# One matmul of 128 columns in place of two of 64 when a row tile's high part weighs V

## The chip, the cores and the metric

The kernel runs on one core of one Trainium2 chip. The metric is the device time of one execution in microseconds (us), as the median over runs.

## What is computed

`x` has 2048 rows of 256 elements; `adj` is a sparse 2048 x 2048 matrix of zeros and ones. Two graph layers follow each other, each with a residual and a layer norm ahead of it. The first, which matters here, is attention with 8 heads of 64 elements under the mask `adj`; the second multiplies with the normalised `adj`.

```python
h = relu(layernorm(x))
q, k, v = (einsum('nd,hdk->hnk', h, W) for W in (Wqs, Wks, Wvs))
scores = einsum('hqk,hmk->hqm', q, k) * kd ** -0.5
scores = scores + 0.01 * eye - 1e16 * (1 - maximum(adj, eye))
x = x + einsum('hqm,hmk,hko->qo', softmax(scores), v, Wo)
h = relu(layernorm(x))
x = x + (dis[:, None] * adj * dis[None, :] @ h) @ W.T + b      # dis = (adj.sum(1) + eps) ** -0.5
```

## The kernel before

Each product of float32 numbers is made of three products of float16 parts: high with high, high with low, low with high. The engines run queues of their own, written out by hand in one order each, and meet by semaphores.

The attention of a head is made in two ways at once. Of the 2048 queries the first 1024 are **row tiles** (8 tiles of 128 queries, `NR`): their scores stand with queries on partitions, so that the softmax's maximum and sum run along a row, and the probabilities are turned by DMA transposes before they weigh V. The other 1024 are **columns**, in two blocks of 512 (`NCB`): their scores are made with keys on partitions, and the probabilities weigh V as they are.

The loop runs over 8 heads x 16 steps (`ST`), 128 steps. In every step TensorE makes scores of two key tiles for a column block (`scores`, L1278 to L1280), weighs the step before the last (`weigh`, L1301 to L1305), and fills buffers `aux_ps` with the jobs of the step: half a row tile's scores (`row`, L1205 to L1209), half a column tile's scores for its maximum (`max`, L1191), and per head two projections (`proj`, L1172) and V (`value`, L1180). There are two `aux_ps` buffers, so a job may be filled when the job two before it is drained. Rows are started in even steps and weighed seven steps later, in odd steps (`TO_WEIGH`), by `weigh_row`.

VectorE drains the jobs: `max` by L897, `row` by L914 (masked scores to SBUF, with the maximum), `proj` by L876 and L878, whose parts L851 to L853 copy into place. In every second step it also makes the low part of the column probabilities (L1087); in the other steps POOL does that (L615). POOL makes the rows' low parts as well (L586, two halves). ScalarE makes the exponentials (L729 columns, L657 rows) and high parts (L733, L666). SyncE issues all DMAs.

The bank `acc_ps` that the column block of the moment doesn't use takes the sum of the row tile. `weigh_row(r)` waits until the row before it is kept (`row_kept`); `weigh` waits for all rows weighed so far where a new column block begins. `keep_row` runs on VectorE at the end of the step that weighs the row (in the last head at the start of the next one): it divides the sum by the row's sum of exponentials. `link` and `settle` are a semaphore increment and a wait for it, which order two dependent VectorE operations. `row_kept` is read by TensorE, by SyncE where a head's results are stored, and by VectorE in the last head.

V stands in `values[:, par, t, :]` as 64 columns low part, 64 columns high part and a column of ones, so the two parts of a key tile lie beside each other.

Of the kernel before, what the change touches and what calls it, by code (L numbers as in the profile page):

```python
# [52 lines left out]
def adj_preln_kernel(nc, x, adj, Wks, Wqs, Wvs, Wo, W1, b1, out):  # L53
# [3 lines left out]
    ALU = mybir.AluOpType  # L57
# [3 lines left out]
    H, _, KD = Wqs.shape  # L61
    P = 128
    NT = N // P
# [48 lines left out]
    def weigh_step(r):  # L112

        return ROW_STEP[r] + TO_WEIGH + LATER.get(r, 0)
# [47 lines left out]
    with ctx:  # L162
        def sb(name, shape, dt):
            return ctx.enter_context(nc.sbuf_tensor(name, shape, dt))

        def pb(name, shape, dt):
            return ctx.enter_context(nc.psum_tensor(name, shape, dt))

        def sem(name):
            return ctx.enter_context(nc.semaphore(name))  # L170
# [8 lines left out]
        values = sb("values", [P, 2, NT, VW], fp16)  # L179
# [18 lines left out]
        row_rec = sb("row_rec", [P, 1], fp32)  # L198
# [28 lines left out]
        def turned_hi(r):  # L227
            first = 12288 + 2048 * (r % 2)
            return work[:, first:first + 1024].bitcast(fp16).rearrange("p (t q) -> p t q", q=P)

        def turned_lo(r):
            first = 13312 + 2048 * (r % 2)
            return work[:, first:first + 1024].bitcast(fp16).rearrange("p (t q) -> p t q", q=P)
# [57 lines left out]
        def last_out(t, tiles):  # L291

            k = OUT_ORDER.index(t)
            return (kept_first if k < 8 else kept_last)[:, k % 8:k % 8 + tiles, OLD:HK]
# [9 lines left out]
        acc_ps = pb("acc_ps", [P, 2, QB], fp32)  # L304
# [7 lines left out]
        def row_bank(g):  # L312

            p, s = min(g // ST, H - 1), g - ST * min(g // ST, H - 1)
            block = min(NCB * p + (s - LAG) // MP, NCB * H - 1) if s >= LAG else NCB * p - 1
            return (1 - block % 2 if block >= 0 else 1), block
# [9 lines left out]
        def group_ps(g):  # L326

            return (scores_flat, flat(aux_ps[0]), flat(aux_ps[1]), flat(acc_ps))[g]
# [9 lines left out]
        def out_row(n): return AGG_ORDER[n // TB] * TB + n % TB  # L338
# [56 lines left out]
        row_kept = sem("row_kept")  # L395
# [361 lines left out]
        def _(dve):  # L757
            v = nc.vector
            chain = {"n": 0}

            def link(ins):

                chain["n"] += 1
                return ins.then_inc(order_dve, 1)

            def settle():

                dve.wait_ge(order_dve, chain["n"])
# [19 lines left out]
            for half in range(2):  # L788
# [6 lines left out]
                for t in range(half * NT // 2, (half + 1) * NT // 2):  # L795
# [6 lines left out]
                                       op0=ALU.mult, op1=ALU.mult).then_inc(rstd_ready, 1)  # L802
# [14 lines left out]
            for g in range(2 * KT):  # L817
                half, t = g // KT, g % KT
# [106 lines left out]
            def keep_row(r):  # L925

                h, t = r // NR, r % NR
                bank, _ = row_bank(weigh_step(r))
                dve.wait_ge(row_weighed, r + 1)
                if 1 <= h < H - 1:  # L930
                    dve.wait_ge(head_stored[t // TB], 16 * h)
                if r == RT - NR // 2:
                    dve.wait_ge(resident_stored, 16 * len(RESIDENT))
                dst = head_out[:, t, :] if h < H - 1 else last_out(t, 1)[:, 0, :]
                link(v.reciprocal(row_rec[:, :], row_sum[:, t:t + 1]))
                settle()
                v.tensor_scalar(dst, acc_ps[:, bank, 0:KD], row_rec[:, 0:1], None, ALU.mult).then_inc(row_kept, 1)  # L937

            dve.wait_ge(consts, NC)

# [148 lines left out]
            for h in range(H):  # L1089
                last = h == H - 1  # L1090
                for s in range(LAST_STEPS if last else ST):
                    n = ST * h + s
                    jobs = JOBS_AT[n] if s < ST else []
                    for r in kept_at(n) if last else ():
                        keep_row(r)
# [14 lines left out]
                    for r in kept_at(n) if not last else ():  # L1110
                        keep_row(r)
# [24 lines left out]
            for n in range(NT):  # L1136
                t = out_row(n)
                dve.wait_ge(y_done, n + 1)
                v.scalar_tensor_tensor(out=x2[:, t, :], in0=y_ps(n), scalar=dis[:, t:t + 1],
                                       in1=x2[:, t, :], op0=ALU.mult, op1=ALU.add).then_inc(y_ready, 1)  # L1140

        @block.tensor
        def _(pe):
            m = nc.tensor
            pe.wait_ge(consts, NC)

            for g in range(2 * KT):
                half, t = g // KT, g % KT
                if t == 0:
                    pe.wait_ge(norm_done, half + 1)  # L1150
                for u in range(8):
                    last = m.transpose(group_ps(g)[:, u * P:(u + 1) * P], h_in[:, half * 8 + u, t * P:(t + 1) * P],
                                       id32[:, :])
# [78 lines left out]
            def weigh_row(r):  # L1232

                bank, col_block = row_bank(weigh_step(r))
                par = r // NR % 2
                pe.wait_ge(hi_turned[r % 2], 16 * (r // 2 + 1))
                for half in range(2):
                    pe.wait_ge(lo_turned[half][r % 2], 16 * (r // 2 + 1))
                if r >= 1:
                    pe.wait_ge(row_kept, r)  # L1240
                if col_block >= 1:
                    pe.wait_ge(acc_used, col_block)
                dst = acc_ps[:, bank, 0:KD]
                for t in range(NT):
                    m.matmul(dst, turned_hi(r)[:, t, :], values[:, par, t, KD:2 * KD], start=(t == 0), stop=False)  # L1245
                    m.matmul(dst, turned_hi(r)[:, t, :], values[:, par, t, 0:KD], start=False, stop=False)  # L1246
                    last = m.matmul(dst, turned_lo(r)[:, t, :], values[:, par, t, KD:2 * KD],  # L1247
                                    start=False, stop=(t == NT - 1))
                last.then_inc(row_weighed, 1)
                rows_weighed["n"] += 1  # L1250

# [115 lines left out]
            for h in range(H):  # L1367
                last_one = h == H - 1
                for s in range(LAST_STEPS if last_one else ST):
                    n = ST * h + s  # L1370
                    jobs = JOBS_AT[n] if s < ST else []
                    if s < ST:
                        scores(h, s, 0)
                    for one in jobs[0:1]:
                        fill(*one)
                    if s < ST:
                        scores(h, s, 1)
                    for r in weighed_at(n):
                        weigh_row(r)
                    if last_one and out_index(s) is not None:  # L1380
                        transpose_heads(out_index(s))
                    for a in range(2):
                        if n >= LAG and n - LAG < H * ST:
                            weigh(n - LAG, a)
                        if a == 0:
                            for one in jobs[1:2]:
                                fill(*one)
                            if last_one and out_index(s - 1) is not None:
                                project_out(out_index(s - 1))
                    for one in jobs[2:]:  # L1390
                        fill(*one)
                    if last_one and s == OUT_STEP - 1:
                        transpose_w1()
                    if last_one and s in IN_LOOP:
                        group_into(*IN_LOOP[s])
# [66 lines left out]
```

## Time and profile before

| | us |
|---|---|
| median of 3 runs (820.24 to 821.58) | 821.56 |
| the profiled execution's own time | 817.28 |
| its span, from the first to the last instruction | 815.5 |
| TensorE matmul busy in it | 729.8 (89%), 9486 instructions |
| TensorE weight load busy (overlaps the matmuls) | 468.0 (57%), 9572 |
| VectorE busy | 640.5 (79%), 1212 |
| ScalarE busy | 593.0 (73%), 558 |
| POOL busy | 460.0 (56%), 233 |
| the 64 rows' matmuls L1245, L1246, L1247 | 1024 of each |

In the profile PE is TensorE's matmul, PEld its weight load, DVE VectorE, ACT ScalarE, POOL GpSimd, SP SyncE. Times are in us from the span's start. Matmuls are pipelined, and their ends are modelled: what a matmul costs in a stream is read from one start to the next, not from its duration. Idle time in square brackets is the engine's idle time just before the instruction, with what ended it. The loop over heads fills about 88 to 690 us; the output and the second layer follow.

### The profile page before, as it was taken

The page shows a single profiled execution, that of the slowest core. Times are in us where ns is not written, and L with a number is a line of the kernel's source. Part 1 is how long each engine was busy: PE and PEld are TensorE (multiplying, and loading weights), DVE is VectorE, ACT ScalarE, POOL GpSimd, SP SyncE. Part 2 cuts the span into 40 slices and gives each one's busy share as a digit, 9 for nine tenths or more (in the row PEclk, how much of TensorE's full clock was granted, in tenths as well). Part 3 has the DMA queues.
Part 4 walks back from the last instruction along what each step waited for, and adds up shares of the span by engine and source line. Part 5 has one row for each costly group of instructions (what it writes and reads, how often), then busy time and mean ns, then how long its engine had stood idle before and what let it go on. Part 6 is the DMA issues. An engine that isn't in the chain of part 4 may idle for free.

```text
span 815.5 us, 22579 instructions
## 1 busy us (share of the span) xinstructions
PE 729.8 (89%) x9486; PEld 468.0 (57%) x9572; DVE 640.5 (79%) x1212; ACT 593.0 (73%) x558; POOL 460.0 (56%) x233
## 2 busy tenths in 40 slices
PE   2557789999999999999999999999999987788998
PEld 1333357565655666576556566755565655655456
DVE  7797888888789888988888788889888868665602
ACT  5876688888877888788788878888888989245110
POOL 1110566767666766686666767676767788534100
PEclk9879999999999999999999999999999989899999
DMA  9997889999989999999999999999999999890002
GB/s 277 386 421 280 254 174 188 212 188 216 205 188 193 217 205 195 202 205 208 209 190 208 205 197 199 203 207 190 244 209 209 217 216 194 178 187 21 1 27 78
DMA packets 335557, 163.10 MB, mean 200 GB/s; under 512 B 308960, under 2 KB 318048, under 8 KB 333408
## 3 DMA queue, kind: packets, MB, share of 16 engines
q1 hardware_dynamic: 335456, 161.65, 90.6%
q8 instruction: 76, 1.25, 0.6%
q14 instruction: 25, 0.20, 0.1%
HBM read 70.65 MB, written 14.16 MB: 104 GB/s over the span
## 4 chain that ended last, share of the span: by engine, by line
PE 59%; DVE 20%; issue 6%; DMA 5%; ACT 3%; POOL 3%; SPq 3%; DVEq 0%; ACTq 0%; POOLq 0%
DVE work L914 6%; PE aux_ps L1191 5%; PE aux_ps L1172 5%; PE aux_ps L1205 5%; DMA work<-work 4%; PE scores_ps L1278 4%; PE scores_ps L1279 4%; PE aux_ps L1209 4%; PE aux_ps L1347 3%; DVE aux_ps L897 3%; PE acc_ps L1247 3%; PE acc_ps L1245 3%; PE acc_ps L1246 3%; POOL work L586 3%; PE scores_ps L1280 3%
## 5 line engine op out<-in xcount | busy, mean ns | idle before, releaser
L586 POOL TENSOR_TENSOR work<-work 128x1024 f16<-128x1024 f32 x128 | 272.8, 2150 | 47.9 <-DMA work<-work 39.1
L615 POOL TENSOR_TENSOR work<-work 128x1024 f16<-128x1024 f32 x64 | 148.6, 2322 | 142.0 <-ACT work L733 141.9
L729 ACT ACTIVATE work<-scores_ps 128x1024 f32<-128x1024 f32 x128 | 130.3, 1018 | 98.1 <-PE scores_ps L1280 88.6
L897 DVE CUSTOM_DVE_ANT_0 aux_ps<-aux_ps,masks 128x1024 f32<-128x1024 f32 x120 | 146.7, 1233 | 44.8 <-PE aux_ps L1191 44.5
L914 DVE CUSTOM_DVE_ANT_0 work<-aux_ps,masks 128x1024 f32<-128x1024 f32 x128 | 155.9, 1218 | 19.6 <-POOL work L586 10.6
L733 ACT ACTIVATE work<-work 128x1024 f16<-128x1024 f32 x128 | 135.3, 1057 | 11.6
L657 ACT ACTIVATE work<-work,row_shift 128x2048 f32<-128x2048 f32 x64 | 127.1, 1987 | 0.0
L1301 PE MATMUL acc_ps<-values,work 128*128 128x65 f16 x1024 | 120.5, 193 | 5.2 <-DVE work L1087 3.6
L666 ACT ACTIVATE work<-work 128x2048 f16<-128x2048 f32 x64 | 121.2, 1894 | 0.0
L1305 PE MATMUL acc_ps<-values,work 128*128 128x65 f16 x1024 | 120.9, 196 | 0.0
L1303 PE MATMUL acc_ps<-values,work 128*128 128x64 f16 x1024 | 120.2, 193 | 0.0
L1301 PEld LDWEIGHTS acc_ps<-values,work 128*128 128x128 f16 x1024 | 97.3, 99 | 30.0 <-DVE work L1087 4.2
L1303 PEld LDWEIGHTS acc_ps<-values,work 128*128 128x128 f16 x1024 | 96.1, 97 | 21.0 <-issue 0.5
L1245 PE MATMUL acc_ps<-values,work 128*128 128x64 f16 x1024 | 101.2, 192 | 5.2 <-DVE masks L937 5.2
L1205 PE MATMUL aux_ps<-packs 128*128 128x512 f16 x256 | 98.0, 383 | 8.1 <-DVE cmax L897 4.8
L1245 PEld LDWEIGHTS acc_ps<-values,work 128*128 128x128 f16 x1024 | 95.0, 99 | 13.0 <-issue 5.7
L1191 PE MATMUL aux_ps<-packs 128*128 128x512 f16 x256 | 78.4, 388 | 26.8 <-DVE row_max L914 11.5
L1247 PE MATMUL acc_ps<-values,work 128*128 128x64 f16 x1024 | 101.5, 195 | 0.0
L1246 PE MATMUL acc_ps<-values,work 128*128 128x64 f16 x1024 | 101.3, 194 | 0.0
L1278 PE MATMUL scores_ps<-packs 128*128 128x512 f16 x256 | 97.5, 381 | 1.4 <-ACT mask_T L650 0.8
L1246 PEld LDWEIGHTS acc_ps<-values,work 128*128 128x128 f16 x1024 | 94.3, 97 | 7.3
L1209 PE MATMUL aux_ps<-packs 65*128 65x512 f16 x256 | 98.1, 383 | 0.0
(167 smaller groups left out, 1384.8 us busy)
## 6 DMA issues: line engine op xcount, KB each, us to landing
masks<-mask_rows SPq DMA_DIRECT2D x83, 512.0 KB, 4.4
work<-in_adj_dram SPq DMA_DIRECT2D x16, 1024.0 KB, 9.4
mask_rows<-packs SPq DMA_DIRECT2D x8, 512.0 KB, 6.8
mask_rows<-masks SPq DMA_DIRECT2D x8, 512.0 KB, 6.6
packs<-split_lo SPq DMA_DIRECT2D x28, 128.0 KB, 2.6
heads_kept<-head_out SPq DMA_DIRECT2D x28, 128.0 KB, 4.3
work<-work SPq DMA_TRANSPOSE x192, 4.4
work<-in_x_dram SPq DMA_DIRECT2D x4, 512.0 KB, 5.4
```

Of the source, the lines that this page charges most:

```text
L586: g_.tensor_tensor(row_lo_sb[:, cols], row_prob(r)[:, cols], row_hi_sb(r)[:, cols], ALU.subtract).then_inc(row_lo, 1)
L615: g_.tensor_tensor(prob_lo(n), prob(s), prob_hi(n), ALU.subtract).then_inc(lo_pool, 1)
L729: a.activation(prob(s), scores_flat, ACT.Exp).then_inc(exp_done, 1)
L733: a.activation(prob_hi(n), prob(s), ACT.Copy).then_inc(hi_done, 1)
L897: v.tensor_tensor_reduce(out=aux_flat(n), in0=aux_flat(n), in1=rows[:, half * HALF:(half + 1) * HALF], scale=1.0, scalar=-3e38, op0=ALU.ad ...
L914: v.tensor_tensor_reduce(out=row_prob(r)[:, cols], in0=aux_flat(n), in1=mask_rows("row", h, t)[:, cols], scale=1.0, scalar=-3e38, op0=ALU. ...
L1205: m.matmul(ps[:, c, :], qA(par)[:, q:q + P], kA(par)[:, k0:k0 + QB], start=True, stop=False)
L1209: last = m.matmul(ps[:, c, :], qB(par)[0:65, q:q + P], kB(par)[0:65, k0:k0 + QB], start=False, stop=True)
L1245: m.matmul(dst, turned_hi(r)[:, t, :], values[:, par, t, KD:2 * KD], start=(t == 0), stop=False)
L1246: m.matmul(dst, turned_hi(r)[:, t, :], values[:, par, t, 0:KD], start=False, stop=False)
L1301: m.matmul(acc(b)[:, u, 0:KD + 1], prob_hi(n)[:, cols], values[:, par, t, KD:VW], start=(t == 0 and u == 0), stop=False, skip_group_check= ...
L1303: m.matmul(acc(b)[:, u, 0:KD], prob_hi(n)[:, cols], values[:, par, t, 0:KD], start=False, stop=False, skip_group_check=True)
```

## The change

In `weigh_row` a key tile had three matmuls into the same 64 columns: turned high part with V's high part, turned high part with V's low part, turned low part with V's high part. Now the turned high part meets both parts of V in one matmul of 128 columns, into 128 columns of the bank; the turned low part with V's high part goes on the upper 64. In `keep_row` VectorE scales the lower half into its place, waits for that, and adds the scaled upper half to it.

```diff
-                v.tensor_scalar(dst, acc_ps[:, bank, 0:KD], row_rec[:, 0:1], None, ALU.mult).then_inc(row_kept, 1)
+                link(v.tensor_scalar(dst, acc_ps[:, bank, 0:KD], row_rec[:, 0:1], None, ALU.mult))
+                settle()
+                v.scalar_tensor_tensor(out=dst, in0=acc_ps[:, bank, KD:2 * KD], scalar=row_rec[:, 0:1], in1=dst,
+                                       op0=ALU.mult, op1=ALU.add).then_inc(row_kept, 1)
...
-                dst = acc_ps[:, bank, 0:KD]
+                both, high = acc_ps[:, bank, 0:2 * KD], acc_ps[:, bank, KD:2 * KD]
                 for t in range(NT):
-                    m.matmul(dst, turned_hi(r)[:, t, :], values[:, par, t, KD:2 * KD], start=(t == 0), stop=False)
-                    m.matmul(dst, turned_hi(r)[:, t, :], values[:, par, t, 0:KD], start=False, stop=False)
-                    last = m.matmul(dst, turned_lo(r)[:, t, :], values[:, par, t, KD:2 * KD],
-                                    start=False, stop=(t == NT - 1))
+                    m.matmul(both, turned_hi(r)[:, t, :], values[:, par, t, 0:2 * KD], start=(t == 0), stop=False,
+                             skip_group_check=True)
+                    last = m.matmul(high, turned_lo(r)[:, t, :], values[:, par, t, KD:2 * KD],
+                                    start=False, stop=(t == NT - 1), skip_group_check=True)
```

## Rows read from the trace of the kernel before

**Rows 1.** Windows table: length, busy time (instructions) of PE, PEld, DVE, ACT, POOL, clock, DMA.
```profile
260.00:340.00 80.00, 77.35 (x1128) 49.66 (x1136) 68.76 (x122) 66.37 (x60) 54.37 (x26) 1.00 0.98 198
```

**Rows 2.** Waits of 88 to 690 us: who waited for whom, total us, times, longest.
```profile
DVE aux_ps L897 <- PE aux_ps L1191: 44.5, 44, 1.6
...
PE aux_ps L1191 <- DVE row_max L914: 11.5, 15, 1.7
```

**Rows 3.** Timeline of TensorE: start, us, line; a 128-column matmul, one row's first matmul, what follows.
```profile
300.03 0.22 PE L1207 MATMUL aux_ps<-eps_id,mask_id 128*128 128x128 bf16 x1
300.08 0.38 PE L1209 MATMUL aux_ps<-packs 65*128 65x512 f16 x1
...
305.17 0.19 PE L1245 MATMUL acc_ps<-values,work 128*128 128x64 f16 x1
...
306.62 0.19 PE L1301 MATMUL acc_ps<-values,work 128*128 128x65 f16 x1
```

**Rows 4.** Timeline of VectorE and TensorE at slot 1 of head 3.
```profile
357.71 0.15 DVE L935 RECIPROCAL row_rec<-row_sum 128x1 f32<-128x1 f32 x1
357.90 0.28 DVE L937 TENSOR_SCALAR head_out<-acc_ps,row_rec 128x64 f32<-128x64 f32 x1
358.10 1.22 DVE L914 CUSTOM_DVE_ANT_0 work<-aux_ps,masks 128x1024 f32<-128x1024 f32 x1
...
358.41 0.19 PE L1301 MATMUL acc_ps<-values,work 128*128 128x65 f16 x1
```

**Rows 5.** Line L1139 of the output: duration in ns, least, median, most.
```profile
L1139 DVE SCALAR_TENSOR_TENSOR packs<-scores_ps,dis,packs x8: 483/484/484, 786.2 to 811.2; 128x256 f32<-128x256 f32 x8
```

**Rows 6.** Timeline of VectorE: slot 3 and slot 4 of head 3, slot 3 of head 1.
```profile
376.81 0.28 DVE L937 TENSOR_SCALAR head_out<-acc_ps,row_rec 128x64 f32<-128x64 f32 x1
377.16 1.22 DVE L914 CUSTOM_DVE_ANT_0 work<-aux_ps,masks 128x1024 f32<-128x1024 f32 x1
...
386.23 1.23 DVE L914 CUSTOM_DVE_ANT_0 work<-aux_ps,masks 128x1024 f32<-128x1024 f32 x1 [0.32 <-PE aux_ps L1209]
...
223.57 1.23 DVE L914 CUSTOM_DVE_ANT_0 work<-aux_ps,masks 128x1024 f32<-128x1024 f32 x1 [1.09 <-POOL work L586]
```

**Rows 7.** Timeline around slots 5 and 6 of head 3: VectorE, then POOL, then TensorE.
```profile
395.07 1.23 DVE L897 CUSTOM_DVE_ANT_0 aux_ps<-aux_ps,masks 128x1024 f32<-128x1024 f32 x1 [0.30 <-PE aux_ps L1191]
...
396.96 0.28 DVE L937 TENSOR_SCALAR head_out<-acc_ps,row_rec 128x64 f32<-128x64 f32 x1
...
399.75 1.22 DVE L1087 TENSOR_TENSOR work<-work 128x1024 f16<-128x1024 f32 x1
...
402.27 1.23 DVE L897 CUSTOM_DVE_ANT_0 aux_ps<-aux_ps,masks 128x1024 f32<-128x1024 f32 x1
...
406.42 1.23 DVE L876 TENSOR_SCALAR split_hi<-aux_ps 128x1024 f16<-128x1024 f32 x1 [1.33 <-PE aux_ps L1172]
...
399.92 3.05 POOL L615 TENSOR_TENSOR work<-work 128x1024 f16<-128x1024 f32 x1 [3.67 <-ACT work L733]
...
403.62 0.61 PE L1172 MATMUL aux_ps<-hT,wqk 128*128 128x512 f16 x2
```

**Rows 8.** Timeline of TensorE after slot 7 of head 3.
```profile
420.93 0.60 PE L1191 MATMUL aux_ps<-packs 128*128 128x512 f16 x2 [0.77 <-DVE row_max L914]
```

**Rows 9.** Timeline of POOL at slot 5 of heads 0 and 5, first and last of six.
```profile
168.43 3.05 POOL L615 TENSOR_TENSOR work<-work 128x1024 f16<-128x1024 f32 x1 [2.71 <-ACT work L733]
...
554.82 3.05 POOL L615 TENSOR_TENSOR work<-work 128x1024 f16<-128x1024 f32 x1 [2.85 <-ACT work L733]
```

**Rows 10.** Timeline of VectorE and POOL at the start of the loop.
```profile
88.03 3.15 DVE L1087 TENSOR_TENSOR work<-work 128x1024 f16<-128x1024 f32 x1
...
87.98 2.13 POOL L615 TENSOR_TENSOR work<-work 128x1024 f16<-128x1024 f32 x1 [2.28 <-ACT work L733]
```

**Rows 11.** Timeline of TensorE at the last two rows' first matmuls.
```profile
702.77 0.21 PE L1245 MATMUL acc_ps<-values,work 128*128 128x64 f16 x1 [3.95 <-DVE masks L937]
...
711.38 0.19 PE L1245 MATMUL acc_ps<-values,work 128*128 128x64 f16 x1 [1.21 <-DVE masks L937]
```

## The prediction

> **What bounds the kernel now.** I read the windows table first, for one stretch in the middle of the loop over heads: of 80 us TensorE is busy 77.35 and VectorE 68.76, at the full granted clock [rows 1]. So TensorE leads and VectorE follows closely, and each number must be asked of both. Then the waits: VectorE waits for TensorE before L897 (44 times, 44.5 us), but TensorE also waits for VectorE before L1191 (15 times, 11.5 us) [rows 2]. The lead therefore changes hands inside every head. The timeline tells where, and it repeats from head to head. Below, "slot i" is row tile i of a head (row 8h+i); slots 0 to 4 are weighed in steps 7 to 15 of their head, slots 5 to 7 in steps 1, 3 and 5 of the next.
>
> **TensorE: what is removed.** 64 rows x 16 key tiles lose one of three pairs of weight load and matmul, but no column: 64+64+64 before, 128+64 after. One row's 48 matmuls take from 305.17 to 306.62, 1.45 us, or 91 ns a tile, 30 ns for 64 columns [rows 3]. The nearest row for 128 columns, with weights of its own, is L1207: the next matmul starts 0.05 us later (55 ns in the finer numbers of 64 such rows, estimated from 300.03 to 300.08) [rows 3]. So a tile becomes 55 + 30 = 85 to 88 ns, and a row saves 16 x 3 to 6 ns, 0.05 to 0.09 us; I take 0.05, since the columns stay. The change is thus small on the engine that it relieves: at most 64 x 0.09 = 6 us if every row were on the path.
>
> The Trainium skill (TensorE: Matmul & The Clock Gate, Back-to-back issue gap) states a sustained 81 ns for a load and matmul of 128 columns, which speaks against the change. By it a tile would take 81 + 30 = 111 ns, and 1024 tiles 20 us more than now, an estimate from that page. The L1207 row, with its own load, contradicts it here; what it would give is a rival below.
>
> **VectorE: what is added.** keep_row becomes reciprocal, multiply, a wait for the multiply, and a second operation on the other 64 columns. Now the operation behind the multiply starts 0.20 us after it (357.90 to 358.10), before its 0.28 us have ended [rows 4]. Behind a wait it can't: the reciprocal of 0.15 us holds the multiply until 0.19 [rows 4], so a wait costs the length and 0.04. The new operation starts 0.28 + 0.04 = 0.32 us after the multiply, and the next one 0.20 after that, as now: +0.32 us a row, 64 x 0.32 = 20.5 us of VectorE. Bounds: 0.20 if the wait cost nothing; 0.52 if the second operation took the 0.48 us of L1139, which has the same operands on 256 columns [rows 5]. I take 0.32, since 64 columns is the multiply's own size. What matters is which slots hide it.
>
> **Slots 0, 2, 4 and 6: hidden.** Behind keep_row VectorE waits for TensorE anyway: slot 4 has 0.32 us of idle time before L914 [rows 6], and 0.08 more, since the next operation could start before the multiply ends; slot 6 has 1.33 us of idle time before L876 [rows 7]. Cost 0; without that cover 0.32 each.
>
> **Slot 3.** L914 starts 0.35 us after the multiply [rows 6], so 0.15 hides and 0.17 reaches TensorE at its next wait for row_max. Four heads are like this. In heads 1 and 4 (and 6) L914 waits for POOL's L586 instead, 1.09 us in head 1 [rows 6]: hidden. 4 x 0.17 = 0.7.
>
> **Slot 7.** From slot 6's L876 VectorE has no idle time until TensorE waits for row_max at 420.93 [rows 8]; keep_row lies inside. 6 heads x 0.32 = 1.9.
>
> **Slot 1.** TensorE's next column block waits for row_kept: L1301 starts at 358.41, the multiply ends at 358.18 [rows 4]. About 0.06 of the 0.23 is the handover, so 0.17 hides and 0.15 is a new wait, in front of everything that TensorE still has in the step. Eight such places (slot 1 of heads 0 to 6, slot 5 of head 6): 1.2.
>
> **Slot 5: the term that decides.** VectorE is led by TensorE at L897 (its last idle time), then runs without a pause through keep_row (396.96) and L914 to L1087 at 399.75. POOL's L615 comes at 399.92, released by ScalarE's L733, which hangs on scores that TensorE made before any of this; keep_row doesn't move it. L615 takes 3.05 us: VectorE was 0.17 ahead, and POOL stood until it was done [rows 7]. The six heads 0 to 5 have the same pair; first and last of POOL's rows are at 168.43 and 554.82 [rows 9]. With +0.32 L1087 comes at 400.07, 0.15 behind POOL. The other order is in the trace: at 87.98 POOL is ahead by 0.05, its L615 takes 2.13 us, and L1087 3.15: it ends at 91.18, 1.07 after POOL [rows 10]. So L1087 would end at 399.92 + 2.13 + 1.07 = 403.12 and not at 400.97: +2.15. The two L914/L897 behind it move by as much. TensorE's L1172 at 403.62 needs the buffer that the L897 of 402.27 gives back (that one and its accumulator read end just then), so L1172 moves by 2.15, and L876 at 406.42 waits for L1172 [rows 7]: nothing hides it, and the 1.33 us of idle time before L876 moves along. 6 x 2.15 = 12.9.
>
> That two SBUF inputs of VectorE and a reading POOL exclude each other, and that the first to start keeps the port for its whole instruction, is what the Trainium skill says too (SBUF — State Buffer, Who interferes with whom).
>
> **The last head.** Rows wait for POOL and transposing DMAs there, so most of it hides. But the weighing of the last two rows waits for the row before to be kept (702.77, idle 3.95; 711.38, idle 1.21) [rows 11]: 2 x 0.32 = 0.6.
>
> **The sum.** +12.9 + 1.9 + 1.2 + 0.7 + 0.6 = 17.3. TensorE's saving counts where it leads: slots 0 to 6 in heads 0 to 6, 49 x 0.05 = -2.4 (slot 7 and the last head not). The two rows where POOL leads may swallow some of a delay: between 0 and 1.4 (1.09 less 0.32, and somewhat less in head 4), I take 0.7. Together +14.2. The profiled execution took 817.28 (span 815.5), so 831.5 by its own time; the median of the runs is 821.56, 4.3 above it, and the same difference gives 835.8, which I forecast. About 0.2% (1.6 us) is what a measurement of this kernel can tell from no change.
>
> **The rivals.**
> - POOL doesn't overtake: if the second operation follows in less than 0.17 more (its lower bound is 0.20), or L615 comes later by as much, slot 5 costs 0.32 and not 2.15, and the sum falls by 6 x 1.83 = 11.0 to +3.2: 824.8. For it speaks only the margin of 0.15. Chance 0.18.
> - The new operation is itself held by POOL, because it reads SBUF (dst) and a scalar from SBUF. In slots 3 and 7 POOL is in the middle of L586; about 1.1 us more in some twelve rows, +13: 849. Against it: L914 reads one SBUF operand at the same time and is never stretched. Chance 0.05.
> - Hidden after all: if the chain through POOL and the transposes sets the loop, as it does in parts of the last two heads, VectorE's additions land in slack and only the tail's 0.6 is left, 822. Against it: VectorE waits for POOL in few rows, and TensorE for VectorE in every head. Chance 0.06.
> - Faster: the row matmuls are bound by their number, not by columns. Then 128 columns cost the 30 ns of 64, a tile 60 instead of 91, a row 0.5 us less, and 49 rows 24 us less against the 17.3: 814. It decides from a tile below 91 - 17.3/(49 x 16) = 69 ns. Against it: 55 ns at L1207 and 0.22 us for 512 columns. Chance 0.04.
> - The weight load in front of a wide matmul shows. Ahead of L1207 stand 512 columns that hide it; here stand 64, 30 ns. If a whole spacing of 30 ns is added, a tile takes 115 ns, a row 0.4 us more, 49 rows 19 us on top of the 17.3: 858. Against it: the 64-column matmuls now hide a load of the same size every 30 ns. Chance 0.02. The page's 81 ns, 111 a tile, lies in this direction.
>
> **How the numbers follow.** The forecast, 835.8, has 0.65. The range reaches from the first rival (824.8, less 0.8 if the two rows led by POOL swallow the whole 1.4) to the forecast with nothing swallowed, no saving and some longer collisions (+3.5): 824 to 839.5; outside stay the others and the tails, about 0.2. Slower: 0.65 + 0.18 + 0.05 + 0.02 = 0.90; same 0.06; faster 0.04.
>
> **What would show it.** One line of three of the row's loads and matmuls is gone (1024 of each), and one row's weighing goes from 1.45 to about 1.40 us. keep_row: multiply to second operation 0.32. Slot 5: POOL's L615 at 2.13 instead of 3.05, L1087 at about 3.0 instead of 1.22, in six heads, and TensorE standing before L1191 and L1172 there, some 2 us. Slot 1: a short wait at L1301 for keep_row. Slots 0, 2, 4: shorter idle time and no other change. If L615 is still 3.05, the slot 5 term was wrong; if a row's weighing takes less than 1.2 us, the TensorE term.

## Result and profile after

The changed kernel takes 835.15 us (median of 4 runs, 834.47 to 835.73) where the kernel before took 820.9 (4 runs, 816.86 to 821.58): a ratio of 1.0194 (95% interval 1.0152 to 1.0236), 14.25 us more. Its profiled execution took 834.47 us with a span of 832.6, against 817.28 and 815.5, so these two traces lie 17.1 us apart. Lines behind L936 have moved by three: the low part L1087 is now L1090, L1172 is L1175, L1191 is L1194, L1301 is L1304; keep_row is L935 (reciprocal), L937 (multiply) and the new L939; the row's two matmuls are L1248 (128 columns) and L1250 (64).

From the page: busy times, the chain by engine, and the groups of the lines that the change touches.

```profile
PE 731.9 (88%) x8462; PEld 465.6 (56%) x8548; DVE 667.8 (80%) x1276; ACT 593.5 (71%) x558; POOL 464.5 (56%) x233
...
PE 50%; DVE 29%; issue 7%; DMA 4%; SPq 4%; POOL 3%; ACT 3%; DVEq 0%; POOLq 0%; ACTq 0%
...
L1194 PE MATMUL aux_ps<-packs 128*128 128x512 f16 x256 | 79.5, 393 | 34.2 <-DVE row_max L914 19.4
...
L1248 PE MATMUL acc_ps<-values,work 128*128 128x128 f16 x1024 | 99.6, 222 | 5.0 <-DVE masks L939 5.0
L1090 DVE TENSOR_TENSOR work<-work 128x1024 f16<-128x1024 f32 x64 | 99.7, 1557 | 0.0
...
L1250 PE MATMUL acc_ps<-values,work 128*128 128x64 f16 x1024 | 98.0, 193 | 0.0
```

TensorE has 1024 matmuls and 1024 loads less (9486 and 9572 before), but its matmuls' busy time isn't smaller (731.9 us, before 729.8): the columns are the same. VectorE is 27.3 us busier than before (640.5). Of that, 64 new operations of 0.28 us are 18. Most of the rest is in one line that the change doesn't touch: L1090 now takes 1557 ns on average (1398 before).

The waits of 88 to 700 us (who waited for whom, total, times, longest):

```profile
DVE aux_ps L897 <- PE aux_ps L1194: 44.2, 44, 3.9
...
PE aux_ps L1194 <- DVE row_max L914: 19.4, 22, 1.8
...
ACT work L729 <- DVE work L1090: 14.5, 9, 2.5
...
DVE work L914 <- POOL work L586: 8.8, 6, 4.3
```

VectorE still waits for TensorE 44 times; TensorE waits for VectorE at this place 22 times and 19.4 us instead of 15 times and 11.5 [rows 2]. ScalarE's exponentials wait 14.5 us for the low part L1090, before 3.4 us for L1087. The lead changes hands as before; where VectorE has it, TensorE now waits longer. Where that is, the timeline tells. First one row's weighing, then slots 1, 5 and 7 of head 3 (start, duration, engine, line; the engines follow each other within a slot).

```profile
301.55 0.22 PE L1248 MATMUL acc_ps<-values,work 128*128 128x128 f16 x1
301.60 0.19 PE L1250 MATMUL acc_ps<-values,work 128*128 128x64 f16 x1
301.63 0.22 PE L1248 MATMUL acc_ps<-values,work 128*128 128x128 f16 x1
...
302.94 0.19 PE L1304 MATMUL acc_ps<-values,work 128*128 128x65 f16 x1
...
366.05 0.28 DVE L937 TENSOR_SCALAR head_out<-acc_ps,row_rec 128x64 f32<-128x64 f32 x1
366.37 0.28 DVE L939 SCALAR_TENSOR_TENSOR head_out<-acc_ps,row_rec,head_out 128x64 f32<-128x64 f32 x1
...
366.35 0.38 PE L1283 MATMUL scores_ps<-mask_T,mask_id 128*128 128x512 bf16 x1
366.80 0.19 PE L1304 MATMUL acc_ps<-values,work 128*128 128x65 f16 x1
...
410.07 0.28 DVE L937 TENSOR_SCALAR head_out<-acc_ps,row_rec 128x64 f32<-128x64 f32 x1
410.39 0.28 DVE L939 SCALAR_TENSOR_TENSOR head_out<-acc_ps,row_rec,head_out 128x64 f32<-128x64 f32 x1
...
413.18 3.07 DVE L1090 TENSOR_TENSOR work<-work 128x1024 f16<-128x1024 f32 x1
...
421.70 1.23 DVE L876 TENSOR_SCALAR split_hi<-aux_ps 128x1024 f16<-128x1024 f32 x1 [1.01 <-PE aux_ps L1175]
...
413.04 2.13 POOL L615 TENSOR_TENSOR work<-work 128x1024 f16<-128x1024 f32 x1 [4.43 <-ACT work L733]
...
416.31 0.20 PE L1304 MATMUL acc_ps<-values,work 128*128 128x65 f16 x1 [0.33 <-DVE work L1090]
...
417.45 0.60 PE L1194 MATMUL aux_ps<-packs 128*128 128x512 f16 x2 [0.60 <-DVE row_max L914]
...
418.90 2.76 PE L1175 MATMUL aux_ps<-hT,wqk 128*128 128x512 f16 x12 [0.47 <-DVE cmax L897]
...
436.51 0.60 PE L1194 MATMUL aux_ps<-packs 128*128 128x512 f16 x2 [1.09 <-DVE row_max L914]
```

- **The row's weighing** goes from 301.55 to 302.94: 1.39 us where it was 1.45 [rows 3]. Over the 64 rows the medians are 1.451 and 1.396; from a wide matmul to the narrow one are 59 ns, back to the next wide one 29.
- **Slot 1**: L939 starts 0.32 after the multiply. TensorE's next column block starts 0.45 after its last scores (366.35 to 366.80), where it started 0.22 after them before: a wait of 0.23.
- **Slot 5**: before, L1087 started 0.17 ahead of POOL's L615 and took 1.22, and POOL took 3.05 [rows 7]. Now POOL starts at 413.04, 0.14 ahead, and takes 2.13; L1090 takes 3.07. From the multiply to the projection are 8.83 us (410.07 to 418.90), before 6.66 (396.96 to 403.62) [rows 7]: 2.17 more. TensorE loses it in parts: against the trace of before 0.23 at L1304 for keep_row, as in slot 1, 0.44 at L1304 for the low part itself, 0.84 at L1194 and 0.62 at L1175. All six heads have this pair, with POOL 0.14 to 0.15 ahead and L1090 at 3.06 to 3.07 us.
- **Slot 6**: the idle time before L876 is 1.01 instead of 1.33 [rows 7]. The 0.32 of keep_row are hidden there.
- **Slot 7**: TensorE waits 1.09 us for row_max at L1194, before 0.77 [rows 8]: 0.32 more.

### The profile page after: what moved, and what is told of

Its sections match the earlier page's. It is cut to its first block, busy times and chain, and to the rows that moved or that the text cites. A ratio compares the mean times of both kernels' runs of the same rounds, so it can differ in the third digit from the quotient of the medians.

```text
span 832.6 us, 20595 instructions
## 1 busy us (share of the span) xinstructions
PE 731.9 (88%) x8462; PEld 465.6 (56%) x8548; DVE 667.8 (80%) x1276; ACT 593.5 (71%) x558; POOL 464.5 (56%) x233
## 4 chain that ended last, share of the span: by engine, by line
PE 50%; DVE 29%; issue 7%; DMA 4%; SPq 4%; POOL 3%; ACT 3%; DVEq 0%; POOLq 0%; ACTq 0%
DVE work L914 7%; PE aux_ps L1175 5%; DVE work L1090 5%; DVE aux_ps L897 5%; PE acc_ps L1248 5%; PE aux_ps L1194 5%; DMA work<-work 3%; PE aux_ps L1350 3%; PE aux_ps L1208 3%; PE scores_ps L1282 3%; PE scores_ps L1281 3%; PE aux_ps L1212 3%; POOL work L586 3%; PE acc_ps L1250 2%; PE aux_ps L1183 2%
## 5 line engine op out<-in xcount | busy, mean ns | idle before, releaser
L586 POOL TENSOR_TENSOR work<-work 128x1024 f16<-128x1024 f32 x128 | 278.8, 2197 | 48.2 <-DMA work<-work 39.3
L615 POOL TENSOR_TENSOR work<-work 128x1024 f16<-128x1024 f32 x64 | 147.3, 2301 | 156.5 <-ACT work L733 156.3
L897 DVE CUSTOM_DVE_ANT_0 aux_ps<-aux_ps,masks 128x1024 f32<-128x1024 f32 x120 | 146.6, 1234 | 44.4 <-PE aux_ps L1194 44.2
L914 DVE CUSTOM_DVE_ANT_0 work<-aux_ps,masks 128x1024 f32<-128x1024 f32 x128 | 155.9, 1218 | 10.9 <-POOL work L586 10.2
L1304 PE MATMUL acc_ps<-values,work 128*128 128x65 f16 x1024 | 121.3, 194 | 9.1 <-DVE work L1090 6.9
L1306 PE MATMUL acc_ps<-values,work 128*128 128x64 f16 x1024 | 121.1, 194 | 0.0
L1304 PEld LDWEIGHTS acc_ps<-values,work 128*128 128x128 f16 x1024 | 97.5, 99 | 38.5 <-DVE work L1090 8.6
L1194 PE MATMUL aux_ps<-packs 128*128 128x512 f16 x256 | 79.5, 393 | 34.2 <-DVE row_max L914 19.4
L1306 PEld LDWEIGHTS acc_ps<-values,work 128*128 128x128 f16 x1024 | 96.6, 97 | 20.5 <-issue 0.5
L1248 PE MATMUL acc_ps<-values,work 128*128 128x128 f16 x1024 | 99.6, 222 | 5.0 <-DVE masks L939 5.0
L1090 DVE TENSOR_TENSOR work<-work 128x1024 f16<-128x1024 f32 x64 | 99.7, 1557 | 0.0
L1248 PEld LDWEIGHTS acc_ps<-values,work 128*128 128x128 f16 x1024 | 92.2, 98 | 13.2 <-issue 6.0
L1250 PE MATMUL acc_ps<-values,work 128*128 128x64 f16 x1024 | 98.0, 193 | 0.0
L1282 PE MATMUL scores_ps<-packs 65*128 65x512 f16 x256 | 97.9, 382 | 0.0
```

Source lines behind the costliest of these rows:

```text
L586: g_.tensor_tensor(row_lo_sb[:, cols], row_prob(r)[:, cols], row_hi_sb(r)[:, cols], ALU.subtract).then_inc(row_lo, 1)
L615: g_.tensor_tensor(prob_lo(n), prob(s), prob_hi(n), ALU.subtract).then_inc(lo_pool, 1)
L897: v.tensor_tensor_reduce(out=aux_flat(n), in0=aux_flat(n), in1=rows[:, half * HALF:(half + 1) * HALF], scale=1.0, scalar=-3e38, op0=ALU.ad ...
L914: v.tensor_tensor_reduce(out=row_prob(r)[:, cols], in0=aux_flat(n), in1=mask_rows("row", h, t)[:, cols], scale=1.0, scalar=-3e38, op0=ALU. ...
L1090: v.tensor_tensor(prob_lo(n), prob(n), prob_hi(n), ALU.subtract).then_inc(lo_dve, 1)
L1248: m.matmul(both, turned_hi(r)[:, t, :], values[:, par, t, 0:2 * KD], start=(t == 0), stop=False, skip_group_check=True)
```

## The experiments

**One part at a time.** The first kernel is the kernel before with VectorE's new operation alone, on the same 64 columns; TensorE works as before.

```diff
-                v.tensor_scalar(dst, acc_ps[:, bank, 0:KD], row_rec[:, 0:1], None, ALU.mult).then_inc(row_kept, 1)
+                link(v.tensor_scalar(dst, acc_ps[:, bank, 0:KD], row_rec[:, 0:1], 0.0, ALU.mult, ALU.mult))
+                settle()
+                v.scalar_tensor_tensor(out=dst, in0=acc_ps[:, bank, 0:KD], scalar=row_rec[:, 0:1], in1=dst,
+                                       op0=ALU.mult, op1=ALU.add).then_inc(row_kept, 1)
```

> The kernel before, with the second VectorE operation alone: three matmuls of 64 columns as before, keep_row in two operations on the same 64 columns (the first is also multiplied by zero, so that the sum stays what it was). Theory (VectorE's 0.32 us a row, above all the order against POOL in slot 5): all of the loss and none of TensorE's saving, 14.3 + 2.4 = +16.7 us on the before, 837.6; POOL's L615 at 2.13 us in slot 5 of six heads and VectorE's L1087-line at 3.07. Rival (the matmul of 128 columns is what costs): within 2 us of the before.

Measured: 836.95 us against 819.46, ratio 1.0198 (1.0161 to 1.0235). The timeline at slot 5 of head 2, VectorE and POOL, shows the order of the changed kernel:

```profile
328.95 3.07 DVE L1090 TENSOR_TENSOR work<-work 128x1024 f16<-128x1024 f32 x1
...
328.81 2.13 POOL L615 TENSOR_TENSOR work<-work 128x1024 f16<-128x1024 f32 x1 [3.65 <-ACT work L733]
```

VectorE's part alone makes the whole loss; the 3 us by which it is more than the changed kernel's 14.25 lie within the intervals. The second kernel has the matmuls of the changed kernel, and keep_row as before on the upper half.

```diff
-                link(v.tensor_scalar(dst, acc_ps[:, bank, 0:KD], row_rec[:, 0:1], None, ALU.mult))
-                settle()
-                v.scalar_tensor_tensor(out=dst, in0=acc_ps[:, bank, KD:2 * KD], scalar=row_rec[:, 0:1], in1=dst,
-                                       op0=ALU.mult, op1=ALU.add).then_inc(row_kept, 1)
+                v.tensor_scalar(dst, acc_ps[:, bank, KD:2 * KD], row_rec[:, 0:1], None, ALU.mult).then_inc(row_kept, 1)
```

> The changed kernel with one operation in keep_row, as before the change, on the upper 64 columns; the product of the high part with V's low part is left out of the result. Theory: TensorE's saving alone, 49 rows x 0.05 us = -2.4 us on the before, 818.5, with slot 5 as in the kernel before (POOL's L615 3.05 us). Rival (the wide matmul costs): about +14, 835.

Measured: 820.92 against 819.46, ratio 1.0013 (0.9972 to 1.0054). The saving is too small to be told from no change; what the run shows is that the wide matmul doesn't cost the 14 us. In its trace the steps behind a row's weighing do gain 0.05 to 0.06 us each. The trace held something else: in two heads, 2 and 5, the pair of slot 5 stands in the turned order, at 2.2 us each. Here is slot 5 of head 2, POOL, then VectorE:

```profile
316.94 4.23 POOL L586 TENSOR_TENSOR work<-work 128x1024 f16<-128x1024 f32 x2 [2.63 <-DMA work<-work]
322.91 2.13 POOL L615 TENSOR_TENSOR work<-work 128x1024 f16<-128x1024 f32 x1 [1.74 <-ACT work L733]
...
320.26 1.19 DVE L851 COPY packs<-split_hi 64x1024 f16<-64x1024 f16 x1
...
323.51 2.62 DVE L1087 TENSOR_TENSOR work<-work 128x1024 f16<-128x1024 f32 x1
```

The transposes came late, so POOL's L586 ran until 321.17, and VectorE's copy L851 beside it took 1.19 us instead of 0.42. In the profile of before the same L586 ran from 316.02 to 320.26, and the copy came at 320.62, only 0.36 after it. The 0.77 us moved L1087 behind L615, and the order turned without keep_row. In head 5 it is the same, with a copy of 1.75 us. So the pair of slot 5 can turn without keep_row's added operation, when a transpose is late. That runs of the kernel before spread from 813 to 828 us may lie in part in such turns, which was not tried further.

**Is it slot 5?** Two kernels: the added operation of the first kernel in slot 5 alone (`if r % NR == 5`), and in all slots but that one (`!=`).

```diff
-                v.tensor_scalar(dst, acc_ps[:, bank, 0:KD], row_rec[:, 0:1], None, ALU.mult).then_inc(row_kept, 1)
+                if r % NR == 5:
+                    link(v.tensor_scalar(dst, acc_ps[:, bank, 0:KD], row_rec[:, 0:1], 0.0, ALU.mult, ALU.mult))
+                    settle()
+                    v.scalar_tensor_tensor(out=dst, in0=acc_ps[:, bank, 0:KD], scalar=row_rec[:, 0:1], in1=dst,
+                                           op0=ALU.mult, op1=ALU.add).then_inc(row_kept, 1)
+                else:
+                    v.tensor_scalar(dst, acc_ps[:, bank, 0:KD], row_rec[:, 0:1], None, ALU.mult).then_inc(row_kept, 1)
```

> The kernel before, with the second VectorE operation (its sum unchanged) in slot 5 alone, one row in eight. Theory (order against POOL): 6 x 2.15 us, about +13 on the before, 832; POOL's L615 2.13 us and VectorE's low part 3.07 us in slot 5 of heads 1 to 6 of the loop. Rival (VectorE's added time): 8 x 0.32 = at most +2.6, 822.

> The kernel before, with the second VectorE operation (its sum unchanged) in every slot but slot 5, seven rows in eight. Theory: slots 7, 1 and 3 and the last rows, 1.9 + 1.2 + 0.7 + 0.6 = +4.4 on the before, 824, and slot 5's L615 at 3.05 us as before. Rival (VectorE's added time): seven eighths of the 17 us, about +15, 834.

Measured: 835.35 against 821.27, ratio 1.0192 (1.0130 to 1.0253), with 8 of the 64 added operations; and 824.75, ratio 1.0055 (1.0023 to 1.0087), with 56. In the second the old order stands in all six heads, here in head 3 (VectorE, POOL; the low part is L1093 in this kernel):

```profile
404.07 1.22 DVE L1093 TENSOR_TENSOR work<-work 128x1024 f16<-128x1024 f32 x1
...
404.25 3.05 POOL L615 TENSOR_TENSOR work<-work 128x1024 f16<-128x1024 f32 x1 [3.76 <-ACT work L733]
```

By medians +14.1 and +3.5 make the +17.5 of the first kernel. The operation in slot 5 makes four fifths of the loss, the seven others together a fifth.

**Is it the order?** In the changed kernel keep_row of slot 5 is moved ahead of the second drain of maxima (L897). Nothing is left out; VectorE has idle time there, so its work behind it comes as early as in the kernel before. A second kernel moves every keep_row of heads 0 to 6 in the same way.

```diff
                     for one in jobs[0:1]:
                         drain(*one)
+                    for r in kept_at(n) if not last and s == 1 else ():
+                        keep_row(r)
...
-                    for r in kept_at(n) if not last else ():
+                    for r in kept_at(n) if not last and not (s == 1) else ():
                         keep_row(r)
```

> The changed kernel with keep_row of slot 5 alone moved ahead of the second max drain of its step, into idle time of VectorE; the same work, the same instructions. Theory (order against POOL in slot 5): 6 x 2.16 us come back, 835.2 - 13.0 = 822 us, POOL's L615 again about 3.05 in slot 5. Rival (VectorE's added time costs, wherever it lies): only what the idle time hides there comes back, 6 x 0.32, 833.2.

> The changed kernel with keep_row of every slot of heads 0 to 6 moved ahead of the second max drain of its step. Theory: slot 5 as in the run that moves it alone, and slots 1 and 3 hide too (1.2 + 0.7 us); slot 7 has no idle time there: about 820 us. Rival (VectorE's added time): about 830.

Measured: 825.56 against 819.46, ratio 1.0054 (1.0014 to 1.0095); all of them moved: 824.62, ratio 1.0046 (1.0015 to 1.0078). Slot 5 of head 3 in the first (VectorE, POOL):

```profile
406.20 1.22 DVE L1090 TENSOR_TENSOR work<-work 128x1024 f16<-128x1024 f32 x1
...
406.45 2.98 POOL L615 TENSOR_TENSOR work<-work 128x1024 f16<-128x1024 f32 x1 [3.82 <-ACT work L733]
```

VectorE is 0.25 ahead, with the same instructions as in the changed kernel. Six operations at another place give back 1.4% of 1.9%, 11.5 us, against 6 x (2.16 - 0.32) = 11.0 expected of the order alone. It holds in five of the six heads; in head 2 a late transpose turned it, as above. Both stayed above what was expected, beside the kernel before of the same chip by some 5 and 6 us; the turn in head 2 is 2.2 of that in either trace, and the rest stays open.

**Where does it turn?** First one and three operations of one column each behind keep_row of slot 5, in the kernel before.

```diff
                 v.tensor_scalar(dst, acc_ps[:, bank, 0:KD], row_rec[:, 0:1], None, ALU.mult).then_inc(row_kept, 1)
+                if r % NR == 5 and h < H - 1:
+                    for i in range(1):
+                        v.memset(diag_junk[:, i:i + 1], 0.0)
```

> The kernel before, with one memset of a single column on VectorE behind keep_row of slot 5 in heads 0 to 6, estimated at 0.06 to 0.1 us from the 0.08 us of the shortest VectorE rows. Theory: VectorE was 0.17 us ahead of POOL, so the order holds, and the cost is at most 6 x 0.1 = 0.6 us: 820, L615 still near 3.0 us in slot 5. Rival (any delay counts in proportion to the 2.15 us for 0.32): 6 x 0.5 = +3.

> The same with three such memsets, 0.18 to 0.3 us. Theory: more than the 0.17 us by which VectorE was ahead, so POOL goes first in six heads: 6 x 2.1 = +12.5, 832, L615 2.13 us and the low part about 3.1 us. Rival (in proportion): 6 x 1.5 = +9; the rival that there is no such threshold is told from the two runs together, 0 and +12.5 here, +3 and +9 there.

Measured: 822.74 and 820.93 against 821.27, ratios 1.0015 (0.9982 to 1.0048) and 1.0010 (0.9973 to 1.0047). Inconclusive: the small operations of 0.06 us ran in the 0.12 us that VectorE stands before L851 anyway, and L615 was still 0.17 and 0.15 behind in head 3. They moved the low part by some 0.02 us, so they tested nothing. (In head 0 of the second a copy stretched beside POOL's L586 left VectorE only 0.01 ahead, and the order still held.) The next kernel puts the delay where it can't hide, between the reciprocal and the multiply, linked, with one, two or three operations by head.

```diff
                 settle()
+                if t == 5:
+                    for i in range((1, 2, 1, 2, 1, 3, 0, 0)[h]):
+                        link(v.memset(diag_junk[:, i:i + 1], 0.0))
+                        settle()
```

> The kernel before, with linked one-column memsets ahead of the multiply in slot 5, each estimated at 0.10 us (0.06 in the runs with memsets behind it, and 0.04 for the wait): one in heads 0, 2 and 4, two in heads 1 and 3, three in head 5. Theory: below the 0.17 us by which VectorE is ahead nothing is lost but 0.1 us, above it the whole instruction of POOL: L615 near 3.0 us and the low part 1.22 us in heads 0, 2, 4; 2.13 and about 3.1 us in heads 1, 3, 5; 3 x 2.1 + 3 x 0.1 = +6.6 us on the before, 828. Rival (in proportion to the delay): all heads alike up to the delay, 1.0 us in all.

Measured: 827.99 against 818.57, ratio 1.0124 (1.0072 to 1.0176). Head 2 with one, head 3 with two (VectorE, POOL each; the low part is L1091 in this kernel):

```profile
324.73 1.22 DVE L1091 TENSOR_TENSOR work<-work 128x1024 f16<-128x1024 f32 x1
...
324.78 3.17 POOL L615 TENSOR_TENSOR work<-work 128x1024 f16<-128x1024 f32 x1 [3.06 <-ACT work L733]
...
401.70 3.13 DVE L1091 TENSOR_TENSOR work<-work 128x1024 f16<-128x1024 f32 x1
...
401.61 2.14 POOL L615 TENSOR_TENSOR work<-work 128x1024 f16<-128x1024 f32 x1 [3.66 <-ACT work L733]
```

One delay (heads 0, 2, 4) leaves VectorE 0.05 ahead and costs 0.12; two (heads 1, 3) put it 0.08 behind and cost 2.16; three (head 5) 0.21 behind, and the low part takes 3.00. Three cost 2.16 as well, and so did the two turned pairs above, 0.60 and 1.16 behind. The price is a step: in this range it doesn't depend on how far one comes too late, but on whether one does. By medians the run is 9.4 us above the kernel before, where 6.6 were expected; the six delays make 6.8 of it, and the rest stays open.

**Can the change be made to pay?** Two kernels are meant to take VectorE out of the race: keep_row moved as above, and the low parts of steps 1 and 3 of heads 0 to 6 given to POOL, before and after the change.

```diff
-    def pool_step(s):
-        return s % 2 == 0
+    def pool_step(n):
+        return n % ST % 2 == 0 or n // ST < H - 1 and n % ST in (1, 3)
```

> The kernel before, with keep_row ahead of the second max drain (heads 0 to 6) and with the column low parts of steps 1 and 3 (heads 0 to 6) on POOL, which stands idle there for about 3.5 us a step, in place of VectorE. Theory: the order against POOL at slot 5 no longer arises, and TensorE's waits for VectorE at slots 5, 6 and 7 (0.16, 0.15 + 0.71 and 0.93 us a head) shrink: 6 x 1.5 = -9 us on the before, 812. Rival (the chain of POOL and transposes sets the loop): POOL's 14 more instructions of 2.1 us cost, above 820.

> The changed kernel with the same two moves. Theory: as the run without the change, with TensorE's saving of about 2.4 us and the last rows' 0.6 us more: 810. If VectorE's second operation costs wherever it lies: 10 us or more above the run without the change.

Measured: 829.28 and 832.77 against 818.57, ratios 1.0118 (1.0081 to 1.0154) and 1.0159 (1.0110 to 1.0207). The theory failed, and the rival's time was right. The waits of 88 to 700 us of the first, then slot 5 of head 4 (VectorE, POOL):

```profile
PE aux_ps L1191 <- DVE row_max L914: 24.6, 19, 4.0
...
DVE work L914 <- POOL work L586: 16.8, 9, 4.7
...
486.79 1.62 DVE L851 COPY packs<-split_hi 64x1024 f16<-64x1024 f16 x1
...
485.99 2.13 POOL L615 TENSOR_TENSOR work<-work 128x1024 f16<-128x1024 f32 x1
```

VectorE didn't leave the race. POOL's added L615 runs just where VectorE copies the parts into place, and the copy L851, 0.42 us in slot 5 of the kernel before, takes 1.10 to 2.34 us there in all six heads, 1.04 to 2.08 in the second kernel. L914 behind it comes late, and TensorE waits for it: of the 24.6 us at L1191 (before 11.5) 9.5 are in these six places, where the kernel before has no such wait. By the starts of ScalarE's exponentials the steps behind these places make 11.9 of the 14.5 us between the two traces (830.0 and 815.5). POOL's fuller queue also brings the rows' low parts (L586) later, for which L914 waits 16.8 us, before 10.6.

The last kernel moves keep_row in the changed kernel so that no slot should pay: all ahead of the second drain of maxima, slot 7's one step later, behind the second row's drain.

```diff
+                    for r in kept_at(n) if not last and s != 5 else ():
+                        keep_row(r)
...
                     for one in jobs[1:2]:
                         drain(*one)
+                    for r in kept_at(n - 1) if not last and s == 6 else ():
+                        keep_row(r)
```

> The changed kernel with keep_row ahead of the second max drain, and that of slot 7 one step later, behind the second row drain, where VectorE has idle time next. Theory: no slot pays any more for the second operation, and slots 5 and 7 give back what the first one cost there; the run with every keep_row early stood at about -0.1 us a head where no late transpose disturbed it, with 0.32 lost at slot 7; so a head takes 0.1 + 0.32 + 0.38 = 0.8 us less than before, 7 heads 5.6, less 0.6 for the last rows: -5 us on the before of the same chip, 814. Rival (late transposes set what is left): no more than the run with every keep_row early, 820 to 825.

Measured: 825.46 against 821.63, ratio 1.0026 (0.9992 to 1.0060). Undisturbed stretches do run ahead of the kernel before, by 0.05 to 0.08 us a slot, some 0.5 us a head. What stays is above all at slot 3 of heads 0, 3 and 6; here head 3 (VectorE, POOL):

```profile
380.32 1.23 DVE L914 CUSTOM_DVE_ANT_0 work<-aux_ps,masks 128x1024 f32<-128x1024 f32 x1 [3.17 <-POOL work L586]
...
378.01 4.22 POOL L586 TENSOR_TENSOR work<-work 128x1024 f16<-128x1024 f32 x2 [3.51 <-DMA work<-work]
```

POOL waited 3.51 us for the transposing DMAs, and VectorE 3.17 for POOL. Such an event costs 2 to 4 us at once and takes back what the slots gained. No version beat the kernel before.

## Why the prediction was right, and where it wasn't

The forecast was 835.8, the median came to 835.15, inside the range and on the side given 0.90. By terms, beside what the two traces show (how much later ScalarE's column exponential, one in each of the 128 steps, starts in the trace of after, and in which step that grows):

| term | forecast, us | traces, us |
|---|---|---|
| slot 5 | +12.9 (6 x 2.15) | +13.0 (6 x 2.16) |
| slot 7 | +1.9 (6 x 0.32) | +2.0 (0.07, 0.68, four times 0.31 to 0.32) |
| slot 1, and slot 5 of head 6 | +1.2 (8 x 0.15) | +1.8 (8 x 0.23) |
| TensorE's saving | -2.4 (49 x 0.05) | -2.3 (41 x 0.056) |
| slot 3, last rows, rows that POOL leads | +0.6 | +2.6, the rest |
| sum | +14.2 | +17.1 |

- **Slot 5.** Right in mechanism, number of places and size, and the runs show it by three ways: alone it makes 14.1 us, all others without it 3.5, and moving it back restores the order and gives back 11.5 us. The Trainium skill (SBUF — State Buffer, Who interferes with whom) says that of a VectorE operation with two SBUF inputs and a GpSimd operation that reads SBUF, the first to start keeps the port for its whole instruction. The traces agree: 1.22 and 3.05 us in one order, 2.13 and 3.07 in the other. In the kernel with the linked delays 0.05 ahead is enough for the one and 0.08 behind for the other. One step of the term was only partly right, the path: the prediction had TensorE stand before L1191 and L1172 for all of it; 1.5 us are there, and 0.7 before L1304, for keep_row and for the low part itself.
- **The wait for the multiply.** 0.32 us, as worked out from the reciprocal's. The rival that POOL holds the new operation is out: L939 takes 0.28 us in all 64 places.
- **Slots 0, 2, 4, 6.** Hidden, as forecast: at slots 0, 2 and 4 the trace of after gains 0.05 to 0.06 and loses nothing, and slot 6 shows its shorter idle time.
- **Slot 1: mis-sized.** The step that failed is "about 0.06 of the 0.23 is the handover, so 0.17 hides". From the end of L939 (366.65) to L1304 (366.80) are 0.15 us, so only 0.09 was hidden, and each of the eight places has the same wait of 0.23.
- **TensorE.** 59 + 29 = 88 ns a tile, the upper end of the 85 to 88 of the forecast; the saving shows in 41 steps (slots 0 to 5), not in 49, since VectorE leads at slot 6. The 81 ns for a load and matmul of 128 columns (the Trainium skill, TensorE: Matmul & The Clock Gate, Back-to-back issue gap) don't hold here: the wide matmul, with weights of its own, took 59.
- **The rest: wrong in what it listed.** The last rows' waits should have grown by 0.6; TensorE's idle time there was 5.16 us before [rows 11] and is 5.0. Of the +2.6, +0.4 lies at the start of the loop, +4.8 between slot 3 and the next head's start, where the prediction had 0.7 for slot 3 and -0.7 "swallowed" by rows that POOL leads, and the last head took 2.6 back. At slot 3 it is late transposes, for which VectorE waits through POOL. The prediction took the heads that have them from the trace of before, 1, 4 and 6 [rows 6]; in the trace of after they are 0 and 3. Heads 1, 4 and 6 come out 0.6, 1.2 and 0.2 shorter there, heads 0 and 3 longer by 1.1 and 4.9. In head 2, which has none in either trace, the stretch grows by 0.16, near the 0.17 of the forecast, in head 5 by 0.8.
- **The median: partly luck.** The profiled pair lies 2.9 above the sum, and the median fits it better, to 0.7 us. The 4.3 us from the profiled execution to the median came from three runs; later sets of 15 to 25 runs of the kernel before have medians of 818.57 to 821.63 and single runs of 813.4 to 827.85. The 0.2% that the prediction took for what a measurement can tell was too small: the interval of the result is 0.4% to either side.

Head 3 of the changed kernel shows such an event in full (POOL, VectorE, TensorE; then the windows: stretch, length, busy time of PE, PEld, DVE, ACT, POOL, granted clock, DMA share, GB/s):

```profile
384.64 4.23 POOL L586 TENSOR_TENSOR work<-work 128x1024 f16<-128x1024 f32 x2 [2.31 <-DMA work<-work]
...
386.95 1.23 DVE L914 CUSTOM_DVE_ANT_0 work<-aux_ps,masks 128x1024 f32<-128x1024 f32 x1 [1.26 <-POOL work L586]
...
391.15 1.03 PE L1194 MATMUL aux_ps<-packs 128*128 128x512 f16 x2 [1.77 <-DVE row_max L914]
```

```profile
385.00:391.00 6.00, 3.80 (x41) 1.98 (x39) 4.67 (x7) 4.84 (x5) 6.00 (x3) 0.94 0.96 228
391.00:397.00 6.00, 5.85 (x51) 4.20 (x52) 2.24 (x6) 3.41 (x3) 5.10 (x3) 0.50 0.39 104
397.00:410.00 13.00, 12.83 (x137) 7.67 (x139) 10.98 (x20) 8.46 (x9) 6.31 (x3) 0.99 0.88 195
```

POOL stood 2.31 us for the transposes, VectorE 1.26 for POOL, TensorE 1.77 for VectorE. Which heads have such events follows the row's matmuls. In all eight traces with three matmuls of 64 columns VectorE waits for POOL behind slot 3 in heads 1, 4 and 6, in all six with the wide matmul in heads 0 and 3, in four of them in head 6 too; other heads have one in a few traces. The kernel with VectorE's part alone belongs to the first kind, the one with TensorE's part alone to the second. So TensorE's part moves these events, which the prediction didn't consider. One thing that it moves as well is the filling of the instruction queues; from the pages, before and after (packets, MB, share):

```profile
q8 instruction: 76, 1.25, 0.6%
...
q8 instruction: 68, 1.11, 0.5%
```

These packets have some 16 KB. In heads 1 and 4 of the first kind and 0 and 3 of the second, one of them starts 0.4 to 2.1 us after the first matmul of slot 3's weighing; in heads 0 and 3 of the first kind and 1 and 4 of the second none does. Head 6 fits less well: in the first kind it is late without one, and two traces of the second have one there and no wait. That such a packet makes the transposes late is a guess from this coincidence, which no run tested, so the cause stays open; so does whether the moved events cost more in all, and with it the size of the term for rows that POOL leads.

## What to carry to other kernels

Ask of an added operation not only who waits for its engine, but whether it changes which of two engines comes first at a shared resource: find pairs whose operation is stretched when it comes second, and read the margin between their starts (here 0.17 us). Where the margin is smaller than the delay, the price is a step, the wait for the other engine's whole operation (2.16 us here, for 0.32 added), in every repetition. The remedy to try first is the operation's place in its queue, into idle time ahead of the pair; moving the work to the other engine put that engine's new instruction in front of the next operation that it holds back, here a copy.

## What the runs showed of the hardware that was not expected

- VectorE's plain copy of 64 x 1024 is stretched beside POOL as well: 1.19 us instead of 0.42 when POOL's L586 was still running, and up to 2.34 beside the L615 that was given to POOL. A slot can thus lose the order twice over, by a copy that it passes on the way.
- Small unlinked operations can cost nothing: 0.06 us operations fitted into the 0.12 us before a copy. To measure a threshold, the delay has to be linked into the chain that is to be moved.
- After TensorE had been busy for 3.80 of 6 us, with a wait of 1.77, its granted clock was 0.50, its lower level of 1.2 GHz, for the next 6 us, and 0.99 again in the 13 us after that: an event of 1.8 us on VectorE's side is followed by a second loss on TensorE's.
